# Two rows a tile instead of three gathered early for the last three quads of a two-layer graph attention kernel

**Trace summary.** The page is one execution under the profiler, slowest core; times in us unless marked ns, Lnnn a source line. Parts: engine busy times, 40 slices in busy tenths (PEclk is TensorE's granted clock), DMA queues, the critical chain, the costliest instruction groups (busy, mean ns, idle before and its releaser), DMA issues.

```text
span 1150.5 us, 17653 instructions
## 1 busy us (share of the span) xinstructions
PE 849.6 (74%) x4400; PEld 621.1 (54%) x4400; DVE 707.9 (62%) x3437; ACT 597.3 (52%) x1758; POOL 652.4 (57%) x663
## 2 busy tenths in 40 slices
PE   2777787777877777888777887786663288788886
PEld 0453254454545454555555554465662277787776
DVE  7234457656665667757665687776441867666765
ACT  2773356776677666666667666766641122222221
POOL 1000543444345447474547777777777777777772
PEclk9996578888788888787888877766676578767876
DMA  9999999999999999999999999992222233333331
GB/s 301 406 346 369 409 403 402 408 383 395 392 407 403 384 394 401 396 373 386 404 394 393 392 389 398 390 355 54 47 51 54 47 71 73 72 73 68 77 73 40
DMA packets 86433, 324.22 MB, mean 282 GB/s; under 512 B 16862, under 2 KB 41793, under 8 KB 53568
## 3 DMA queue, kind: packets, MB, share of 16 engines
q1 hardware_dynamic: 49328, 277.65, 61.3%
q0 software_dynamic: 20544, 37.49, 12.7%
q10 hardware_dynamic: 16464, 7.98, 2.7%
HBM read 316.02 MB, written 12.85 MB: 286 GB/s over the span
## 4 chain that ended last, share of the span: by engine, by line
DMA 29%; PE 24%; POOL 22%; issue 11%; ACT 8%; DVE 3%; SPq 2%; POOLq 0%; ACTq 0%; DVEq 0%
DMA ring<-adj 28%; PE ps_code L1043 11%; POOL shared L575 8%; POOL ring L575 7%; PE ps_sum L973 3%; POOL shared L542 3%; POOL ring L561 3%; PE ps_sum L978 2%; ACT shared L665 2%; PE ps_h L1010 1%; ACT shared L728 1%; PE ps_sum L969 1%; PE ps_sum L975 1%; PE ps_move L953 1%; SPq L432 1%
## 5 line engine op out<-in xcount | busy, mean ns | idle before, releaser
L542 POOL DMA_INDIRECT shared<-table,idx_all x320 | 321.2, 1004 | 376.5 <-DVE idx_all L1731 283.7
L1043 PE MATMUL ps_code<-ring,fold_w 128*128 128x512 fp8e5 x1024 | 345.2, 469 | 106.6 <-DMA ring<-adj 105.9
L1043 PEld LDWEIGHTS ps_code<-ring,fold_w 128*128 128x128 fp8e5 x1024 | 104.1, 115 | 246.3 <-issue 201.9
L1676 DVE COPY keys<-ps_h 128x2 f32<-128x2 f32 x32 | 5.2, 162 | 201.2 <-PE ps_h L1002 201.2
L561 POOL DMA_INDIRECT early_buf<-table,idx_all x96 | 105.4, 1098 | 33.5 <-issue 27.2
L575 POOL DMA_INDIRECT shared<-table,idx_all x100 | 100.0, 1000 | 30.5 <-issue 30.2
L953 PEld LDWEIGHTS ps_move<-prob,pick 128*128 128x128 f32 x512 | 83.0, 239 | 34.1 <-DVE prob L1346 27.8
L575 POOL DMA_INDIRECT ring<-table,idx_all x88 | 85.3, 969 | 26.8 <-issue 26.8
L953 PE MATMUL ps_move<-prob,pick 128*128 128x13 f32 (+1 forms) x512 | 80.8, 298 | 25.4 <-DVE prob L1346 25.4
L705 ACT ACTIVATE pick<-shared 128x1024 f32<-128x1024 uint8 x64 | 67.1, 1048 | 56.3 <-PE ps_sum L978 56.3
L713 ACT ACTIVATE score<-score 128x34 f32<-128x34 f32 (+3 forms) x64 | 17.2, 269 | 147.1 <-DVE score L1312 146.8
(11 more groups left out here) (224 smaller groups left out, 1998.1 us busy)
## 6 DMA issues: line engine op xcount, KB each, us to landing
ring<-adj SPq DMA_DIRECT2D x256, 1024.0 KB, 8.5
shared<-table,idx_all POOLq DMA_INDIRECT x420, 2.7
table<-tab ACTq DMA_DIRECT2D x16, 264.0 KB, 15.4
out<-x_sb SPq DMA_DIRECT2D x32, 128.0 KB
table<-tab ACTq DMA_DIRECT2D x27, 132.0 KB, 9.8
ring<-table,idx_all POOLq DMA_INDIRECT x124, 2.6
early_buf<-table,idx_all POOLq DMA_INDIRECT x96
table<-tab SPq DMA_DIRECT2D x5, 132.0 KB, 2.4
```

The lines of the kernel that those rows point to most:

```text
L542: nc.gpsimd.indirect_dma_start(to, None, tables[0][0:N, :], bass.IndirectOffsetOnAxis(ap=idx_all[:, 2 * m + s, k:k + 1], axis=0), bounds_c ...
L1043: done = nc.tensor.matmul(ps_code[:, s, :], fold_w[:, fold, :], ring8[:, slot, k, :, 0], start=(fold == 0), stop=(fold == FOLDS - 1))
```

**Old kernel.**

| what | value |
|---|---|
| time, median of 3 runs (lowest to highest) | 1153.01 us (1152.7 to 1154.43) |
| profiled execution: its own time, its span | 1152.26 us, 1150.5 us |
| mean granted TensorE clock | 0.778 of full |
| busy share of the span: PE, DVE, ACT, POOL | 74%, 62%, 52%, 57% |
| chain that ended last: DMA, PE, POOL, issue | 29%, 24%, 22%, 11% |
| gathers: L542 (layer 0), L561 (early), L575 (late) | 320, 132, 188 |

**Computes.**

```python
h = jnp.maximum(_layernorm(x), 0.0)
x = x + _L0_gnn_ref(h, adj, ...)       # one head: softmax over neighbours of leaky_relu(f_1 + f_2.T), times h @ W0
h = jnp.maximum(_layernorm(x), 0.0)
x = x + _L1_gnn_ref(h, adj, ...)       # four heads of 32 columns, the same with h @ W1
```

**Change tried.** The three passes after the stream carry two slots instead of three (`DIRECT` is 3). `early_slots` of pairs 26 to 31 becomes 2, and so `late_rows` becomes six instead of four: 24 early gathers in place of 36, and 200 late ones in place of 188. The order of `by_rows` stays the same.

```diff
-    passes = STREAM_PASSES + [Pass(NG, tile, QUAD, 0, DIRECT) for tile in range(13 * QUAD, NT, QUAD)]
+    passes = STREAM_PASSES + [Pass(NG, tile, QUAD, 0, DIRECT - 1) for tile in range(13 * QUAD, NT, QUAD)]
```

**Outcome.** Run time went up by 0.53%.

The changed kernel took 1160.1 us (median of 8 runs, 1157.77 to 1164.04), the kernel before, run beside it, 1154.62 us. The ratio is 1.0053 (95% interval 1.0036 to 1.007), some 6.1 us more (4.2 to 8.1); the two medians lie 5.5 us apart. The profiled execution of the changed kernel is the slowest of its eight, 1164.04 us with a span of 1162.3 us, so its 11.8 us over the span of before are not the typical difference. What it shares with the other seven is where the time lies.

A forecast was written before the change was run, and what follows sets the result against it. GpSimd's gather issue was taken as the bound, its late stage unable to start before the last table store. 1153.0 + 15.0 (late gathers added) - 7.7 (earlier late start) gave about 1160.3 us, range 1157.5 to 1162.5 us.

The forecast's parts named there:

- That GpSimd's queue is the limit: From the end of the stream on, GpSimd's issue of gathers bounds the kernel: one per 1.30 us early, 1.25 us late.
- The late term: Late stage: 12 added gathers cost 12 x 1.25 = 15.0 us, all on the path.
- The early term: Ahead of the late stage: 12 fewer gathers free 15.6 us, 7.7 us cashed, as late gathers need the last table store.
- Half a microsecond to read the flag behind the wait: Start of the late stage: flag read after VectorE's release at 881.26 us, so first late gather near 882.0 us.
- Half a microsecond back from less overlap with VectorE's early sums: First late gathers: less overlap with VectorE's early sums may give back half a microsecond; not in the sum.
- That layer 0's last pairs would not finish sooner: Layer 0's tail: VectorE waits for TensorE and ScalarE, so fewer early gathers won't bring the last store forward from 881.26 us.
- the strongest counter-case: Layer 0's tail: lighter queue lands the last store by 874 us, GpSimd never waits, -0.6 us, 1152.4 us; no separate chance.
- That more time for VectorE would only become waiting: VectorE starts early sums at about 882 instead of 890.99 us, with less to sum, but then waits longer for late rows.

**Why the prediction was right, and which of its small terms were not.**

The main cause: GpSimd issues gathers one after another and sets the end; the 12 gathers that the change moves cost 15.1 us behind the last table store, and ahead of it give back only about 9 of the 15.6 us that they took there, because GpSimd then has to wait for that store. With two late pairs (12 gathers) allowed to start ahead of the store, so that the wait was filled, the changed kernel took 1155.7 us against 1154.6 us before; with the wait, 1160.1 us.

That the time forecast, 1160.3 us, came within 0.2 us is partly luck. The forecast was 7.3 us on top of the 1153.0 us of three runs. The kernel before took 1154.62 us in eight runs, 1.6 us more, and the medians of the two kernels lie 5.5 us apart, 1.8 us less than forecast (6.1 us by the ratio, 4.2 to 8.1). The two misses nearly cancel.

- **That GpSimd's queue is the limit** was read from gathers standing 0.30 us apart and from VectorE waiting for their rows. It held: 12 late gathers that nobody reads made the kernel 16.0 us slower (11.3 to 20.8).
- **The late term, 12 x 1.25 = 15.0 us.** It held: from its first gather to its last, the late stage grew by 15.08 us in the trace.
- **The early term: of 15.6 us freed ahead of the store, 7.7 us cashed as an earlier start of the late stage.** With the early gathers alone left out, the kernel gained 9.5 us (5.1 to 13.9), and the whole change costs 6.1 us (4.2 to 8.1), so some 15.1 - 6.1 = 9.0 us are cashed. The term may be about a microsecond too small; the intervals hold 7.7 as well. The profiled execution of the changed kernel cashed only 3.2 us, since its stream ended 4 us later than in the profile of before. Its weight is new: before, GpSimd came to the late stage 8.1 us after VectorE was let go by the last store, and a late store cost nothing; now it counts: in that execution the last store let VectorE go 4.2 us later than in the profile of before.
- **Half a microsecond to read the flag behind the wait.** The read itself took 0.50 us, but a branch and 0.81 us more follow it, so the first late gather came 1.59 us after the store had landed (884.90 to 886.49 us). Counted as the prediction counts, from VectorE's release, it is 1.00 us (885.49 to 886.49) and 0.99 us with the early gathers alone left out, against the 0.7 us allowed (881.26 to about 882.0): 0.3 us short. Before, all this ran in the shadow of the queue: the flag was read at 880.87 us, with six early gathers still to run.
- **Half a microsecond back from less overlap with VectorE's early sums.** It did not come. Four late gathers of the kernel before and five of the changed one ran beside VectorE's work on the early rows and took 1.4 to 2.1 us each; together they are longer than the usual 0.94 us by 3.46 us in both traces. The sum of 1160.3 us did not count it.
- **That layer 0's last pairs would not finish sooner** because GpSimd's queue is lighter; that they would was the strongest counter-case. It held in the traces: VectorE waits there for ScalarE's copy of the sums (6.52 us ahead of its last normalisation before, 6.67 us after), not for gathers, and from a normalisation at the end of the stream to its release by the last store it is 97.4 us before and 97.3 us after.
- **That more time for VectorE would only become waiting:** its waits for late rows went from 26.4 to 59.3 us.

The Trainium skill bears on how the limit is recognised: its page "Perfetto Trace Analysis", section "Optimizing DMA Performance", counts a kernel as bound on the DMA sequencer when the issuing engine's track is solid DMA slices. This trace agrees: the transfers took 0.32 of the DMA engines' time in the late stage, and GpSimd's gathers stood 0.30 us apart.

**What to carry to other kernels.**

When an in-order queue sets the end, moving work along it is neutral only while the queue stays full. Find the event that the later part must wait for, measure by how much the queue is behind it (here the last early gather ended at 889.4 us and the last store let VectorE go at 881.3 us: 8.1 us), and move no more than that ahead of it or away from it: four gathers moved (5.2 us) changed nothing that could be measured, twelve (15.6 us) cost 6.1 us. Work that may run before such an event is worth keeping there up to that point, even where another engine has a little more to do for it (VectorE was busy for 707.9 us before and 705.4 us after).

**What the runs showed of the hardware.**

- Most gathers of 128 rows take GpSimd the same time whatever their use: 1.30 us from start to start in the early form, with its bounds check, and 1.25 us without one; 12 that nobody read took as long as 12 that were needed. Where two late pairs were given a bounded range, the first nine of their 12 gathers ran at 1.30 us too.
- GpSimd's sequencer runs ahead of its gathers: in the kernel before it passed the wait for the last store and read a flag at 880.87 us with six gathers still to run ahead of the next one in program order, which started at 889.71 us. That is how a wait hides behind a full queue.
- Some gathers take 1.4 to 2.1 us while VectorE works on the early rows. GpSimd's timeline of the kernel before, then VectorE's at the same time:

```profile
893.49 0.94 POOL L575 DMA_INDIRECT shared<-table,idx_all  x1 [0.30 <-issue]
894.74 1.43 POOL L575 DMA_INDIRECT shared<-table,idx_all  x1 [0.30 <-issue]
896.47 1.53 POOL L575 DMA_INDIRECT shared<-table,idx_all  x1 [0.30 <-issue]
898.31 2.13 POOL L575 DMA_INDIRECT shared<-table,idx_all  x1 [0.30 <-issue]
900.74 2.13 POOL L575 DMA_INDIRECT shared<-table,idx_all  x1 [0.30 <-issue]
```

```profile
893.52 1.23 DVE L1502 TENSOR_TENSOR early_buf<-early_buf,early_score 128x1024 f32<-128x1024 f32 x1
...
895.44 1.74 DVE L1502 TENSOR_TENSOR ring<-ring,code_rest 128x1536 f32<-128x1536 f32 x1
...
897.88 1.74 DVE L1502 TENSOR_TENSOR ring<-ring,code_rest 128x1536 f32<-128x1536 f32 x1
...
900.32 1.74 DVE L1502 TENSOR_TENSOR ring<-ring,code_rest 128x1536 f32<-128x1536 f32 x1
```

  In the kernel without the store wait the first late gathers, at 873.66 to 884.05 us, took 0.99 to 1.00 us, and those from 885.36 us on, 1.1 us after VectorE was let go to the early rows, 1.5 to 1.9 us: the longer ones go with VectorE's work, not with the start of the late stage. It is not the large multiplications alone: the changed kernel's first late gather took 1.63 us and ended at 888.12 us, before the first of them. The Trainium skill, "SBUF — State Buffer", section "SBUF: two separate sides", describes a lock on ports that VectorE and GpSimd share, held for a whole instruction; for a VectorE instruction with two inputs in SBUF it counts only against a GpSimd instruction that reads SBUF. The trace agrees in part. The 2.13 us gathers begin during a multiplication and end only after it. But the gather at 893.49 us (0.94 us) and the multiplication at 893.52 us (1.23 us) overlap, and neither took longer than usual. No run here took VectorE's work away, so the mechanism stays unshown.
